# Causal mask of the attention maxima: from VectorE's add-and-minimum to products on TensorE, with the second layer's order planned anew

## The diff under test

1. TensorE adds the mask. Behind the score products of a use on the diagonal (12 uses in a task) come four small bf16 products: a half of the identity (or of the identity with its halves swapped) times a half of the mask, accumulated onto the last 128 columns. They read 64 rows each and write 128 or 64 columns, twice that where the bank holds two pairs.
2. VectorE takes every maximum with the plain reduction, one instruction for a use: 12 in a task on the diagonal, where there were 32 custom ones. The scores are no longer written back.
3. Two constants, `later_t` and `later_s` (128 x 128), are cast to bf16 at the start, where before `later_s` was a padded row of 512 columns in f32.
4. The planner gets the new step lengths, and nearly all wish constants of the second layer have new values.

```diff
@@ vector_cast
-        for name in ("earlier_t", "earlier_s", "swap"):
+        for name in ("earlier_t", "earlier_s", "later_t", "later_s", "swap"):
             self.k.nc.vector.tensor_copy(self.k.bf[name], self.w(name)).then_inc(ready, 1)
@@ constants
-MAX_SHIFT, SUM_SHIFT, TURN_SHIFT, OUT_SHIFT = -0.1, -1.62, -1.69, 1.48
-B_AFTER, Y_AFTER, T_BEFORE = 0.26, 2.76, 2.49
-ROUTE_LEAD = (48.16, 88.72)
-SCATTER_LEAD, GATHER_AFTER, TOTAL_AFTER = 172.16, -12.27, 126.48
-PHASE_SHIFT = (-1.02, -2.56, 0.74, 0.0)
-PROJECT_FIRST, PROJECT_EACH = 1.02, 0.41
-PATIENCE2, LOATH2 = 0.1, 2.02
-LAST_TASKS, LAST_SHIFT = 14, 5.67
-ATTENTION = 30.02
-SLOTS = [(0, 51.42), (2, 33.76), (9, 20.22), (TASKS, 34.81)]
+MAX_SHIFT, SUM_SHIFT, TURN_SHIFT, OUT_SHIFT = -0.1, -0.51, -2.82, 1.14
+B_AFTER, Y_AFTER, T_BEFORE = 0.0, 2.78, 2.75
+ROUTE_LEAD = (60.09, 89.46)
+SCATTER_LEAD, GATHER_AFTER, TOTAL_AFTER = 87.58, 25.25, 148.0
+PHASE_SHIFT = (-0.18, -9.36, -6.57, 0.0)
+PROJECT_FIRST, PROJECT_EACH = 0.99, 0.55
+PATIENCE2, LOATH2 = 0.1, 3.14
+LAST_TASKS, LAST_SHIFT = 14, 34.67
+ATTENTION = 32.49
+SLOTS = [(0, 51.42), (2, 33.76), (9, 20.22), (TASKS, 49.5)]
-FIRST_PACE = 6.99
-DENSE = 13
-SINGLE = 0.63
+FIRST_PACE = 6.92
+DENSE = 27
+SINGLE = 0.6
@@ plan_start, plan_attention
-    dve("cast", ("cast",), 20.0, 0.6, since=8.0)
+    dve("cast", ("cast",), 20.0, 1.0, since=8.0)
-    diagonal = {128: 0.25, 256: 0.38, 384: 0.51, 512: 0.64}
+    longest = {128: 0.62, 256: 1.15, 384: 0.88, 512: 1.14}
-            pe("max", ("max", i, u), wish, score[n] * len(pairs), ("load", i), lag=0.32, fills=2)
-            heads = 2 * len(pairs)
-            dve("top", ("top", i, u), wish, heads * diagonal[n] if seg == blk // 4 else 1.14, ("max", i, u),
+            pe("max", ("max", i, u), wish, score[n] * len(pairs) + (0.08 * len(pairs) if seg == blk // 4 else 0.0), ("load", i), lag=0.32, fills=2)
+            dve("top", ("top", i, u), wish, longest[n], ("max", i, u),
@@ AttentionMax
-    def tensor(self):
+    def tensor(self, ready):
                     for x in range(2):
-                        p = E.matmul(banks.bank("max", i, m)[:, x, first:first + n], *self.keys_queries(i, blk, a, x, seg, n), start=True, stop=True)
+                        p = E.matmul(banks.bank("max", i, m)[:, x, first:first + n], *self.keys_queries(i, blk, a, x, seg, n), start=a == pairs[0], stop=True, skip_group_check=True)
+                if seg == blk // 4:
+                    e.wait_ge(ready, 11)
+                    for queries in range(2):
+                        for x in range(2):
+                            p = self.forbid(banks.bank("max", i, m), x, queries, len(pairs) > 1, n - CH)
                 p.then_inc(banks.filled, 1)
+
+    def forbid(self, tile, x, queries, both, off):
+        half = CH // 2
+        rows, first = slice(half * x, half * x + half), half * queries
+        place = self.k.bf["ident" if queries == x else "swap"][rows, :]
+        later = self.k.bf["later_t" if queries == x else "later_s"][rows, first:CH]
+        if both:
+            dst, later = tile[:, x, :].rearrange("p (a n) -> p a n", a=2)[:, :, off + first:off + CH], later.unsqueeze(1).broadcast_to([half, 2, CH - first])
+        else:
+            dst = tile[:, x, off + first:off + CH]
+        return self.k.nc.tensor.matmul(dst, place, later, start=False, stop=True, skip_group_check=True)
@@ AttentionMax.vector
-                if seg == blk // 4:
-                    for a in pairs:
-                        first = a * (TILE // 2) if len(pairs) > 1 else 0
-                        for x in range(2):
-                            h = 2 * a + x
-                            p = V.tensor_tensor_reduce(tile[:, x, first:first + n], tile[:, x, first:first + n], self.w("later_s", TILE - n, TILE), -1.0, 3e38, ALU.add, ALU.min,
-                                                       accum_out=self.later[:, h, blk - 4:blk - 3] if seg else top[:, h, blk:blk + 1])
-                    p.then_inc(*banks.empties("max", i, m))
+                into, at = (top, blk) if seg < 1 else (self.later, blk - 4)
+                if len(pairs) > 1:
+                    V.tensor_reduce(into[:, :, at].rearrange("p (a x) -> p a x", x=2), narrow(tile, n), AX, ALU.max, negate=True).then_inc(*banks.empties("max", i, m))
                 else:
                     a, = pairs
-                    V.tensor_reduce(top[:, 2 * a:2 * a + 2, blk], tile[:, :, 0:n], AX, ALU.max, negate=True).then_inc(*banks.empties("max", i, m))
+                    V.tensor_reduce(into[:, 2 * a:2 * a + 2, at], tile[:, :, 0:n], AX, ALU.max, negate=True).then_inc(*banks.empties("max", i, m))
@@ the sums' wait for the casts
-                    e.wait_ge(ready, 9)
+                    e.wait_ge(ready, 11)
```

More of the change, by code:

```diff
@@ L3261, in tensor_program @@
                   experts.tensor_turned(), experts.tensor_gate(), experts.tensor_up(), experts.tensor_down(), aout.tensor_sums(), aout.tensor(),
-                  amax.tensor(), amax.tensor_turn(), asum.tensor(ready), asum.tensor_weigh(), ordered=True)
+                  amax.tensor(ready), amax.tensor_turn(), asum.tensor(ready), asum.tensor_weigh(), ordered=True)
         def scalar_program():
@@ L3384, in arrays @@
     parts = [("wdown", pad(a1["Wc_down"], P)), ("wqup", a1["Wq_up"]), ("wkup", pad(a1["Wkv_up"][:, :AD], 32)),
-              ("wvup", pad(a1["Wkv_up"][:, AD:], VW)), ("later_s", np.concatenate([np.zeros((P, TILE - CH), f32), later], axis=1)), ("earlier_t", later.T), ("earlier_s", np.roll(later.T, CH // 2, axis=0)), ("swap", np.roll(np.eye(P, dtype=f32), CH // 2, axis=0)),
+              ("wvup", pad(a1["Wkv_up"][:, AD:], VW)), ("later_t", later), ("later_s", np.roll(later, CH // 2, axis=0)), ("earlier_t", later.T), ("earlier_s", np.roll(later.T, CH // 2, axis=0)), ("swap", np.roll(np.eye(P, dtype=f32), CH // 2, axis=0)),
               ("sumcolumn", np.tile((np.arange(VW) == AD).astype(f32), (P, 1))),
```

## The computation

```python
def _L1_attn_ref(x, Wc_down, Wq_up, Wkv_up, Wc_proj):
    latent = x @ Wc_down
    q = (latent @ Wq_up).reshape(Bsz, Tlen, N_HEAD, HEAD_DIM)
    kv = latent @ Wkv_up
    k, v = (kv[..., :HEAD_DIM], kv[..., HEAD_DIM:])
    att = jnp.einsum('bthd,bsd->bhts', q, k) * scale
    att = jnp.where(causal[None, None], att, -jnp.inf)
    att = jax.nn.softmax(att, axis=-1)
    y = jnp.einsum('bhts,bsd->bthd', att, v).reshape(Bsz, Tlen, C)
    return y @ Wc_proj
# second layer: x + attention(norm(x)) + experts(norm(x)), where the experts' part
# (router, top 2 of 8, SwiGLU) is run in two loops, one on the result of the other
```

## Baseline

| | us |
|---|---|
| median of 3 runs | 1337.61 (1336.43 to 1338.46) |
| the profiled execution | 1339.74, span 1338.0 |
| TensorE busy | 1199.7 (90%), mean granted clock 0.965 |
| VectorE busy | 1121.8 (84%) |
| ScalarE busy | 870.4 (65%) |
| GpSimd busy | 490.8 (37%) |

### Its profile

How to read it: one execution, slowest core, us unless ns; L and a number is a source line. 1 busy time by engine, 2 the same in 40 slices (tenths; PEclk the granted TensorE clock), 3 DMA queues, 4 the chain that set the end, 5 groups by cost and what they waited for, 6 DMA issues and landing times.

```text
span 1338.0 us, 27505 instructions
## 1 busy us (share of the span) xinstructions
PE 1199.7 (90%) x10276; PEld 566.6 (42%) x10276; DVE 1121.8 (84%) x2829; ACT 870.4 (65%) x1195; POOL 490.8 (37%) x449
## 2 busy tenths in 40 slices
PE   5788998899989989698999899999999999999996
PEld 1233332343433323265554545545544444444533
DVE  6498789969898779689989799888998889998864
ACT  2567997798887888453467565555655665666573
POOL 5543464245515862310035530455204444000035
PEclk8788999999999999789999999999999999999998
DMA  7333233333232342247456743445434454322212
GB/s 238 89 115 123 82 100 108 97 115 99 91 112 91 119 132 98 81 113 196 133 140 181 201 117 86 127 132 155 114 85 117 125 138 127 82 71 72 65 34 71
DMA packets 128868, 152.95 MB, mean 114 GB/s; under 512 B 15936, under 2 KB 90560, under 8 KB 128352
## 3 DMA queue, kind: packets, MB, share of 16 engines
q1 hardware_dynamic: 110384, 129.09, 33.1%
q0 software_dynamic: 8192, 16.79, 4.4%
q10 hardware_dynamic: 10160, 5.32, 1.4%
HBM read 109.33 MB, written 41.81 MB: 113 GB/s over the span
## 4 chain that ended last, share of the span: by engine, by line
PE 45%; DVE 25%; ACT 13%; issue 5%; DMA 5%; POOL 3%; SPq 2%; DVEq 0%; ACTq 0%; POOLq 0%
PE ax_sums L2740 7%; ACT m_act_h L476 5%; DVE second_pair L2678 4%; DVE am_top L2683 4%; PE first_pair L444 4%; PE first_pair L432 4%; PE second_pair L2777 4%; PE second_pair L2649 3%; ACT ax_prob L2801 3%; PE second_pair L3055 3%; PE second_bank L3071 2%; PE second_bank L3039 2%; PE second_pair L3071 2%; PE second_pair L3039 2%; DMA stack<-mp_part 1%
## 5 line engine op out<-in xcount | busy, mean ns | idle before, releaser
L2801 ACT ACTIVATE ax_prob<-second_pair 128x1024 f32<-128x1024 f32 (+1 forms) x320 | 293.2, 939 | 167.3 <-PE second_pair L2754 109.9
L476 ACT ACTIVATE m_act_h<-first_pair,const 128x1024 f32<-128x1024 f32 x256 | 270.3, 1114 | 56.1 <-PE first_pair L432 40.6
L2678 DVE CUSTOM_DVE_ANT_0 second_pair<-second_pair,const 128x384 f32<-128x384 f32 (+3 forms) x512 | 236.6, 519 | 23.3 <-PE second_pair L2649 22.3
L2933 POOL DMA_INDIRECT slot_tokens<-xn,mr_slots x128 | 124.6, 973 | 299.5 <-PE second_pair L2777 105.6
L2963 POOL DMA_INDIRECT m_back<-slot_results,mr_slots x128 | 122.0, 953 | 253.8 <-PE second_pair L2777 167.5
L2740 PE MATMUL ax_sums<-ax_prob,al_vs 128*32 128x512 f32 (+3 forms) x1536 | 163.9, 500 | 5.0 <-ACT ax_prob L2801 3.9
L432 PE MATMUL first_pair<-m_terms,w1s 96*128 96x512 bf16 x512 | 147.6, 394 | 22.0 <-ACT m_act_h L476 21.7
L2683 DVE TENSOR_REDUCE am_top<-second_pair 128x2 f32<-128x1024 f32 x128 | 154.9, 1219 | 13.8 <-PE second_pair L2649 13.0
L444 PE MATMUL first_pair<-m_act_h,const 128*32 128x512 f32 x1024 | 129.0, 605 | 8.2 <-DVE m_prod L491 5.9
L530 POOL TENSOR_TENSOR m_both<-m_prod,m_both 128x512 f32<-128x512 f32 x64 | 86.4, 1365 | 124.8 <-DVE m_both L491 124.7
L2777 PE MATMUL second_pair<-al_qs,al_ks 51*128 51x512 bf16 (+3 forms) x768 | 115.8, 329 | 13.9 <-ACT ax_prob L2801 6.2
(11 more groups left out here) (387 smaller groups left out, 2359.9 us busy)
## 6 DMA issues: line engine op xcount, KB each, us to landing
m_wt<-in_experts SPq DMA_DIRECT2D x96, 384.0 KB
m_share<-shares SPq DMA_DIRECT2D x128, 256.0 KB
m_rows<-slot_tokens SPq DMA_DIRECT2D x60, 128.0 KB
slot_results<-m_y SPq DMA_DIRECT2D x60, 128.0 KB
stack<-mp_part SPq DMA_DIRECT2D x48, 128.0 KB
m_terms<-stack SPq DMA_DIRECT2D x64, 96.0 KB, 3.6
qstack<-ap_qpart SPq DMA_DIRECT2D x48, 128.0 KB
al_qs<-qstack SPq DMA_DIRECT2D x32, 192.0 KB, 3.7
```

Of the source, the lines that this page charges most:

```text
L476: A.activation(self.act_h[:, slot, :, :], banks.bank("up", n, ep)[:, :, :], ACT.Gelu, bias=self.w("b1", 4 * half + ep, 4 * half + ep + 1)) ...
L2678: p = V.tensor_tensor_reduce(tile[:, x, first:first + n], tile[:, x, first:first + n], self.w("later_s", TILE - n, TILE), -1.0, 3e38, ALU. ...
L2801: A.activation(dst, src, ACT.Exp, scale=SCALE).then_inc(*banks.empties("sum", i, u))
L2933: G.indirect_dma_start(self.tokens[g], bass.IndirectOffsetOnAxis(ap=self.route.slots[g][second][:, i:i + 1], axis=0), self.entry.zn(GC * g ...
```

## Forecast, written ahead of the run

No single engine was taken to bound the second layer; its chain alternates between TensorE (45%) and VectorE (25%). The moved mask's 5 to 12 us and the order's 3 to 5 summed to about -12: 1326 us, 8 in 10 between 1308 and 1342.

## Measured

Run time went up by 0.77%.

| | before | after |
|---|---|---|
| median, us | 1339.27 (11 runs, 1336.41 to 1344.35) | 1348.93 (11 runs, 1344.40 to 1357.43) |
| ratio to before | | 1.0077, 95% interval 1.0050 to 1.0104 |
| profiled execution, us | 1339.74, span 1338.0 | 1344.98, span 1343.2 |
| VectorE busy | 1121.8 | 1084.1 |
| TensorE busy | 1199.7 | 1214.1 |

The account below looks back on a forecast made before the run.

Parts of the forecast that it names:

- VectorE is relieved of 42 us, of which a third to a half comes back: Second layer's diagonal maxima: plain reductions replace 512 custom instructions, saving VectorE 42 us, of which 14 to 21 us returns.
- TensorE pays 19 us for the masks, of which half lands: Second layer: four small mask products in each of 192 uses add 19 us to TensorE, about 9 us lost.
- TensorE's 94% is latency that counts as busy: Second-layer windows: TensorE's busy share of about 94% counts matmul latency, so it has more room than it shows.
- the net gain of 5 to 12 us from the moved mask: Second layer: VectorE's returned 14 to 21 us against TensorE's lost 9 us, put at some 5 to 12 us.
- Fewer, longer holds of PSUM pairs are neutral: Second layer's PSUM pairs: held fewer times but longer, claimed to be neutral.
- The new order shortens waits by 3 to 5 us: Second layer: the new order, planned for a lighter VectorE, should shorten some waits, allowed 3 to 5 us.
- The strongest way to the other side: Second layer: TensorE's 19 us land whole, VectorE's relief idles, order brings nothing; about 1347 us; slower by over 0.2%: 0.20.

## Review

### Why the kernel became slower

**The main cause is the new order of the second layer.** "New instructions" are the mask products on TensorE with plain reductions on VectorE; "old order" is the order on each engine and the PSUM banks of the kernel before. With the new instructions in the old order the kernel took 1340.9 us against 1341.0 for the kernel before (ratio 0.9985, 0.9964 to 1.0007); with the old instructions in the new order it took 1362.4 (1.0132, 1.0102 to 1.0162); with both new, 1348.9 against 1339.3 (1.0077, 1.0050 to 1.0104). In the old order the moved mask is worth nothing, and the order that was planned for it costs some 8 us by the medians and 12 by the ratios.

The prediction was 1326 us, between 1308 and 1342, and faster with a chance of 0.70. Its steps:

- *VectorE is relieved of 42 us, of which a third to a half comes back.* The relief was sized well. Its busy time in the second layer fell from 674.4 to 637.6 us, by 37. What came back can be sized only through the mask's cost: in the old order relief and mask cancel, and a second copy of the mask costs 16.9 us there (15.5 in the profiles). So the relief is worth an estimated 15 to 17 us, if the first copy costs what the second does; no run has the relief alone.
- *TensorE pays 19 us for the masks, of which half lands.* This step failed. It rested on the claim that TensorE's 94% is latency that counts as busy, with room behind it. Issuing the masks twice cost 16.9 us in the old order and 12.1 in the new one by the medians (21 and 9 by the ratios), 15.5 in the profiles of both. TensorE's added busy time for the first copy was 11.4 us in the old order, for the second 18.2 us, of which idle time took up only 2.8. So about 15 us land and not 9, and the net gain of 5 to 12 us from the moved mask is gone: with it TensorE waits 12.5 us less and works 11.4 us more, in the same time.
- *Fewer, longer holds of PSUM pairs are neutral.* No run isolates it; it is part of the sum that came to nothing in the old order.
- *The new order shortens waits by 3 to 5 us.* This step failed, and it decides the sign. It took for granted that an order planned with the right lengths is no worse than the old one. With the new step lengths and the old wishes the kernel took 1353.2 us (1.0120, 1.0085 to 1.0156), so planning anew lost the time by itself, and the new wishes didn't win it back. Every newly planned order that was run with the new instructions took 1349 to 1353 us, and only the old one 1341. Whether the old order is an unusually good one, or the new ones share a fault, the runs don't separate.
- *The strongest way to the other side was 1347 us*, by TensorE's 19 us landing whole, VectorE's relief turning into idle time and an order that brings nothing. These terms don't add up to that: 19 us on top of 1337.6 with nothing in return make about 1357. So its closeness to the 1349 measured is luck. Of its terms, TensorE's cost did land nearly whole, but VectorE's relief paid for it, and the order cost 8 us or more instead of nothing.

**Where the order loses it.** Counted from the second layer's first step, the last task's maxima are done at 734.1 us instead of 730.9. Behind them stand 39 exponentials of the attention, 8 more than before, that take 33.2 us of ScalarE instead of 26.6. The last result of the expert blocks is written later as well, at 734.6 us instead of 729.1, so that the last row of gathers, 40 us long on GpSimd, starts at 738.2 us instead of 732.2. Both strands that end the kernel are late, and the layer takes 789.6 us instead of 779.2; in the old order with the same instructions it takes 778.1, with the gathers at 732.2 and 31 exponentials behind the last maxima.

**No single edit of the tail repaired it.** Taking away the one visible stall, 5.0 us in which TensorE waited for a VectorE copy that stood behind an instruction waiting for a gather, left the time at 1351.2 us. Putting back the two wishes of the tail brought the exponentials down to 33, the attention's end 4 us forward, and the gathers' start 10 us back, to 1352.4 us. Sums, maxima and expert blocks share a TensorE that is busy 94% of the time up to the last maxima, which fits that moving one strand forward moved another back. What is shown is that the order as a whole loses the time, and that both ends come late; which decision of the planner in the 700 us before sets that off was not isolated.

**Clock.** The mean granted clock was 0.965 before and 0.964 after, so it doesn't explain the result. Before that stall TensorE ran at a granted clock of 1.00, and behind it at half speed. The windows of the changed kernel (granted clock is the third number from the right):

```profile
1305.00:1309.00 4.00, 4.00 (x56) 1.44 (x48) 0.00 (x0) 3.60 (x6) 3.00 (x4) 1.00 0.45 116
...
1314.00:1316.00 2.00, 1.80 (x8) 0.20 (x8) 0.74 (x2) 0.00 (x0) 1.70 (x2) 0.50 0.34 89
1316.00:1318.00 2.00, 2.00 (x12) 0.85 (x8) 0.00 (x0) 1.23 (x2) 1.39 (x3) 0.50 0.52 141
...
1320.00:1322.00 2.00, 2.00 (x25) 0.65 (x22) 0.62 (x3) 1.82 (x2) 1.59 (x2) 1.00 0.26 64
```

After 5 us of waiting eight products that weigh the values took 1.94 us at the 1.2 GHz level, where eight of the same form took 1.06 us at the 2.4 GHz level in the same tail:

```profile
1314.20 1.94 PE L2751 MATMUL ax_sums<-ax_prob,al_vs 128*32 128x512 f32 x8 [4.99 <-DVE ax_y L2827]
...
1320.53 1.06 PE L2751 MATMUL ax_sums<-ax_prob,al_vs 128*32 128x512 f32 x8
```

That idleness brings the array down to half its clock is also what the Trainium skill says in "TensorE: Matmul & The Clock Gate", section "What's actually happening"; the trace agrees, with 0.50 behind the wait. The stall and its slow products were slack, as the edit that removed the stall showed.

### What to carry to other kernels

Before paying one engine to relieve another, find out what the paying engine's time is worth: issue its added work once more, order unchanged. Here a VectorE relief worth an estimated 15 to 17 us bought nothing, because TensorE, busy 94%, charged about 15 us for the masks. And where a greedy planner makes the order, a change of instructions and a change of order are two changes: run the new instructions in the old order, and keep that order if the new one doesn't beat it. Where two strands end a kernel together, as the gathers and the attention's sums do here, a tail edit that helps one must be read on the start of the other.

### What the runs showed that was not expected

- A modelled busy share of 94% on TensorE, of which part is matmul latency, behaved like a nearly full engine: when 18.2 us of work were added, the 50.3 us of idle time shrank by only 2.8 us.
- The same instruction change was worth nothing in the old order and 13 us in the new one by the medians (1362.4 to 1348.9 us), 7 by the ratios. And a plan with truer step lengths gave a slower kernel than a plan with the lengths of instructions that were no longer there (1353.2 against 1340.9 us).
- 512 custom instructions and their 512 accumulator reads gave way to 192 reductions, and VectorE's busy time fell by only 37 us. From start to start a reduction of 1024 elements takes 1.13 us and one of 768 takes 0.86, about 1.05 ns for each further element. The custom instruction takes nearly the same for each: 0.52 us for 384 columns and 0.38 us for 256, as here in the kernel before:

```profile
1273.48 0.47 DVE L2678 CUSTOM_DVE_ANT_0 second_pair<-second_pair,const 128x256 f32<-128x256 f32 x1
...
1273.86 0.47 DVE L2678 CUSTOM_DVE_ANT_0 second_pair<-second_pair,const 128x256 f32<-128x256 f32 x1
```

So what was saved is the fixed part of each instruction. The Trainium skill, "VectorE: DVE Perf Modes", section "🔬 The perf-mode tier table (the rule you actually need)", states that `tensor_reduce` has only the single-rate mode, in SBUF and in PSUM; the equal cost of an element agrees with that.
